# Last stage of a four-layer kernel: centred output weights, a turned output product, and the routing by eight-largest

**Profile.** How to read it: one execution, slowest core, us unless ns; L and a number is a source line. 1 busy time by engine, 2 the same in 40 slices (tenths; PEclk the granted TensorE clock), 3 DMA queues, 4 the chain that set the end, 5 groups by cost and what they waited for, 6 DMA issues and landing times.

```text
span 196.5 us, 3374 instructions; the slowest of 8 cores (190.8 to 196.5 us)
## 1 busy us (share of the span) xinstructions
PE 163.6 (83%) x1155; PEld 129.4 (66%) x1155; DVE 125.2 (64%) x326; ACT 97.2 (49%) x231; POOL 47.7 (24%) x51
## 2 busy tenths in 40 slices
PE   7379699999959999977977886989899988982880
PEld 5258399987848998767966685756565554561750
DVE  0169944965884668793593838486468996347832
ACT  2049436788675666542422146061378787731200
POOL 1005955699002211244342200021000000101011
PEclk9958999999999999997999998799999999999669
DMA  5999880840000000000000000000000000000001
GB/s 140 253 319 258 291 260 28 257 176 2 0 0 0 3 0 0 3 0 0 5 2 0 0 3 0 0 0 2 1 4 3 6 3 4 4 0 0 0 0 55
DMA packets 5716, 10.24 MB, mean 52 GB/s; under 512 B 1852, under 2 KB 3268, under 8 KB 5572
## 3 DMA queue, kind: packets, MB, share of 16 engines
q1 hardware_dynamic: 5412, 8.99, 15.1%
q10 hardware_dynamic: 288, 1.05, 2.0%
HBM read 9.71 MB, written 0.26 MB: 51 GB/s over the span
## 4 chain that ended last, share of the span: by engine, by line
PE 59%; DVE 19%; ACT 7%; issue 6%; DMA 4%; POOL 1%; SPq 0%; POOLq 0%; DVEq 0%; ACTq 0%
PE bank L451 11%; PE bank L512 8%; PE bank L698 5%; DMA xT<-in_xT 4%; PE bank L644 4%; DVE nmax L1309 3%; PE bank L682 3%; PE bank L727 2%; PE bank L482 2%; PE bank L467 2%; DVE sk L1155 2%; PE bank L417 2%; PE bank L434 2%; PE bank L617 2%; PE bank L583 2%
## 5 line engine op out<-in xcount | busy, mean ns | idle before, releaser
L1309 DVE TENSOR_REDUCE nmax<-bank 128x2 f32<-128x512 f32 x32 | 21.7, 688 | 6.5 <-PE bank L644 6.3
L342 POOL TENSOR_TENSOR s_lo<-sq,s_hi 128x256 fp32r<-128x256 f32 x20 | 15.0, 752 | 41.9 <-ACT s_hi L921 41.9
L354 POOL TENSOR_TENSOR ln_rstd<-ln_mv,half 128x2 f32<-128x2 f32 (+1 forms) x8 | 5.2, 650 | 80.0 <-DVE ln_mv L1232 80.0
L512 PE MATMUL bank<-m_hi,s_lo 128*128 128x256 f32 x64 | 20.1, 314 | 5.0 <-ACT s_hi L921 4.1
L887 ACT ACTIVATE eq<-bank,bq_neg 128x256 f32<-128x256 f32 x32 | 15.2, 474 | 15.3 <-PE bank L451 14.6
L921 ACT ACTIVATE s_hi<-sq 128x256 fp32r<-128x256 f32 x32 | 13.0, 413 | 15.6 <-DVE sq L1195 15.4
L1195 DVE TENSOR_TENSOR sq<-sq,bank 128x256 f32<-128x256 f32 x32 | 12.8, 409 | 12.0 <-PE bank L496 12.0
L981 ACT ACTIVATE probs<-bank 128x512 f32<-128x512 f32 x32 | 18.3, 595 | 3.1 <-PE bank L669 2.8
L1168 DVE SCALAR_TENSOR_TENSOR sq<-bank,bq,eq 128x256 f32<-128x256 f32 x32 | 15.2, 479 | 7.2 <-ACT eq L891 7.0
L451 PE MATMUL bank<-xT_hi,wq_lo 128*128 128x256 f32 x64 | 19.3, 302 | 0.0
L512 PE MATMUL bank<-m_lo,s_hi 128*128 128x256 f32 x64 | 18.5, 290 | 0.0
(11 more groups left out here) (192 smaller groups left out, 403.8 us busy)
## 6 DMA issues: line engine op xcount, KB each, us to landing
sq<-in_wqT SPq DMA_DIRECT2D x4, 512.0 KB, 9.7
wo<-in_woT SPq DMA_DIRECT2D x1, 2048.0 KB, 17.0
raw<-in_wqkv SPq DMA_DIRECT2D x1, 768.0 KB, 6.9
raw<-in_win SPq DMA_DIRECT2D x1, 648.0 KB, 8.0
sq<-in_wkT ACTq DMA_DIRECT2D x1, 512.0 KB, 4.7
xT<-in_xT SPq DMA_DIRECT2D x2, 256.0 KB, 8.0
sq<-in_wvT ACTq DMA_DIRECT2D x1, 512.0 KB, 8.4
x<-in_x SPq DMA_DIRECT2D x1, 512.0 KB, 10.2
```

Source lines behind the costliest of these rows:

```text
L342: pool.tensor_tensor(s_lo[:, i % RING, :], sq[:, n, half_tokens(X)], s_hi[:, i % RING, :].bitcast(F32), ALU.subtract).then_inc(s_lo_ready[ ...
L512: mm = pe.matmul(bank_y[X][:, t * D:(t + 1) * D], lhs, rhs, start=n == 0 and m == 0 and t == 0, stop=n == H0 - 1 and m == 2, skip_group_ch ...
L1309: dve.tensor_reduce(nmax[:, u // 4, :, u % 4], bank_s[u % 2][:, :].rearrange("p (t n) -> p t n", t=TPH), AX.X, ALU.max, negate=True).then_ ...
```

**Timings so far.**

| what | before |
|---|---|
| time, median of 3 runs (lowest to highest) | 197.68 us (197.48 to 197.95) |
| profiled execution: its own time, span of its slowest core | 198.62 us, 196.5 us (core 4) |
| spans of the cores 0 to 7, us | 196.3, 194.3, 191.0, 191.8, 196.5, 193.4, 190.8, 191.0 |
| mean granted TensorE clock of the cores 0 to 7 | 0.942, 0.959, 0.982, 0.975, 0.948, 0.958, 0.982, 0.982 |
| busy on core 4: PE, DVE, ACT, POOL | 163.6, 125.2, 97.2, 47.7 us |
| share of the chain that ended last: PE, DVE, ACT, issue, DMA | 59%, 19%, 7%, 6%, 4% |
| core 4, 176.60 to 182.70 us: PE busy, DVE busy, granted clock | 2.42 us, 4.59 us, 1.00 |
| core 4, 182.70 to 188.60 us: PE busy, DVE busy, granted clock | 5.23 us, 3.86 us, 0.52 |

**Computes.**

```python
x = L0_attn_hidden_states                       # (4, 512, 256)
x = _layernorm(x + _L0_attn_ref(x, ...))        # linear attention, 16 heads
x = _layernorm(x + _L0_ffn_ref(x, ...))         # 8 low-rank experts, one picked per token
x = _layernorm(x + _L1_attn_ref(x, ...))        # softmax attention, 16 heads of 16
x = _layernorm(x + _L1_ffn_ref(x, ...))         # the last stage, below

# end of _L1_attn_ref; the context is transposed before it is laid out by rows
ctx = jnp.transpose(ctx, (0, 1, 3, 2)).reshape(B, T, D)
return ctx @ Wo + bo

# _L1_ffn_ref: E = 8 experts, F = 32, rank 16, the 2 best experts of each token
scores = softmax(einsum('bsh,he->bse', x, G))
value, indices = top_k(scores, 2)
w = einsum('bsk,bske->bse', value, one_hot(indices, E))
gated = silu(einsum('bsh,efh->bsef', x, gate_w)) * einsum('bsh,efh->bsef', x, up_w)
out = einsum('bsef,bse,ehf->bsh', gated, w, down_w)
out = out + einsum('bser,bse,ehr->bsh', einsum('bsh,erh->bser', x, lora_A), w, lora_B)
```

**Change tried.**

- The rows of the output weights and the output bias are centred once (their mean over the 256 features is taken off), by seven ScalarE instructions in the projection loop of the first layer (`centre_rows`, at i == 16). The sum that is normalised for tile 1 then has mean zero, as the kept x2 has.
- Of tile 1 the output product is made twice: turned (`out_project_turned`, with the turned residual added by products with the identity), for the experts' products, and by rows, for the statistics and the residual. The turned one isn't scaled by 1/sigma; that factor goes into tanh's scale, the logits, the low-rank part and the hidden values.
- The routing logits get products of their own (`expert_route`, 8 columns); the up products come later.
- The two experts are picked by an eight-largest instruction (`dve.max`) and a match (`match_replace`).
- Residuals of tile 1's attention and of both expert outputs are added by products with the identity, and the statistics and the normalisation read PSUM.
- Both turns of hidden values stand ahead of the first down products; `hid` has a buffer for each tile, `hidT` still one.

```diff
-        x3T_hi, x3T_lo = sb("x3T_hi", [KD, P], F32R), sb("x3T_lo", [KD, P], F32R)
-        th, sg, uw, hid, hidT = sb("th", [E1 * F1]), sb("sg", [E1 * F1]), sb("uw", [E1 * F1]), sb("hid", [3 * P]), sb("hidT", [3, P])
-        rt = {n: sb(f"rt_{n}", [E1]) for n in ("rel", "e", "key1", "pick1", "less", "key2", "both", "w")}
-        rm = {n: sb(f"rm_{n}", [1]) for n in ("max", "sum", "rsum", "kmax1", "max2", "kmax2")}
-
+        x3T_first = sb("x3T_hi", [KD, P], F32R), sb("x3T_lo", [KD, P], F32R)
+        th, sg, uw, hidT = sb("th", [E1 * F1]), sb("sg", [E1 * F1]), sb("uw", [E1 * F1]), sb("hidT", [3, P])
+        rt = {n: sb(f"rt_{n}", [HALVES, E1]) for n in ("top", "rel", "e", "w")}
+        marked = sb("marked", [HALVES, 2 * E1])
+        rm = {n: sb(f"rm_{n}", [HALVES]) for n in ("sum", "rsum", "factor")}
+        half_rstd = sb("half_rstd", [1])
+
+
+        x3T_hi, x3T_lo = ((whole(first), spare_[:, 0, :].rearrange("p (k n) -> p k n", k=KD)) for first, spare_ in zip(x3T_first, (s_hi, s_lo)))
+        hid = [eq[:, 2 * o:2 * o + 2, :].rearrange("p a n -> p (a n)") for o in range(HALVES)]
...
+        N_HOMES, X3T_HOMES, ROUTE_HOME, GATE_HOMES, UP_HOMES, TURN_HOMES, OUT_HOMES = (2, 4), (3, 0), 7, (3, 6), (2, 5), (2, 0), (3, 1)
...
             def keep_x2(X):
 
                 pool.wait_ge(x2_ready, TPH * X + 1)
-                pool.wait_ge(update_in, 32)
+                pool.wait_ge(rows_centred, 3)
                 pool.tensor_tensor(xk[:, X, :], xf[:, TPH * X, :], bo[:, :], ALU.add).then_inc(x2_kept, 1)
 
             pool.memset(ksel[:, :, :, :], 0.0).then_inc(ksel_zeroed, 1)
             pool.memset(half[:, :], -0.5).then_inc(half_ready, 1)
 
+            pool.memset(logits[:, :, E1:], OUT_OF_RANGE).then_inc(route_padded, 1)
+            pool.memset(two[:, :, 2:], OUT_OF_RANGE).then_inc(route_padded, 1)
             pool.memset(bn_all[:, :, 6:8], 0.0).then_inc(bn_padded, 1)
             pool.memset(bn_all[:, :, 8:9], D * LN_EPS).then_inc(bn_padded, 1)
             for c in range(2):
@@ -698,20 +710,40 @@
                     pe.matmul(bank[home][:, :], m_hi[:, 0, 0:P], m_hi[:, 1, :], start=True, stop=True)
 
 
-            HOMES = ((2, 3), (0, 6))
+            def attention_residual():
+
+                take(X3T_HOMES[1])
+                pe.wait_ge(consts_in, 16 * len(CONSTS))
+                pe.wait_ge(x2_kept, 2)
+                for k in range(KD):
+                    pe.matmul(bank[X3T_HOMES[1]][:, k * P:(k + 1) * P], xk[:, 1, k * P:(k + 1) * P], ident[:, :], start=k == 0, stop=False, skip_group_check=True)
+
+            def attention_residual_rows():
+                take(N_HOMES[1])
+                pe.matmul(bank[N_HOMES[1]][:, 0:D], ident[:, :], xk[:, 1, :], start=True, stop=False, skip_group_check=True)
+
+            def out_project_turned():
+
+                pe.wait_ge(cx_ready, 4)
+                for k in range(KD):
+                    for t in range(TPH):
+                        mm = pe.matmul(bank[X3T_HOMES[1]][:, k * P:(k + 1) * P], wo1[:, t, k * P:(k + 1) * P], cx[:, t, P:2 * P], start=False, stop=t == TPH - 1, skip_group_check=True)
+                mm.then_inc(x3T_done, 1)
+                last_read[X3T_HOMES[1]] = (x3T_lo_ready, 2)
 
             def out_project(o):
-                home = HOMES[o][0]
-                take(home)
+                home = N_HOMES[o]
+                if o == 0:
+                    take(home)
                 pe.wait_ge(cx_ready, 2 * o + 2)
-                pe.wait_ge(wo1_in, 16)
+                pe.wait_ge(rows_centred, 3)
                 for t in range(TPH):
-                    mm = pe.matmul(bank[home][:, 0:D], cx[:, t, o * P:(o + 1) * P], wo1[:, t, :], start=t == 0, stop=t == TPH - 1)
+                    mm = pe.matmul(bank[home][:, 0:D], cx[:, t, o * P:(o + 1) * P], wo1[:, t, :], start=o == 0 and t == 0, stop=t == TPH - 1, skip_group_check=o == 1)
                 mm.then_inc(wo_done, 1)
-                last_read[home] = (r3_ready, o + 1)
+                last_read[home] = (r3_ready, 1) if o == 0 else (x3_ready, 2)
 
             def turn_x3(o):
-                home = HOMES[o][1]
+                home = X3T_HOMES[o]
                 take(home)
                 pe.wait_ge(x3_ready, o + 1)
                 turn(xk, o, 1, home).then_inc(x3T_done, 1)
@@ -723,38 +755,43 @@
                 pe.wait_ge(x3T_lo_ready, o + 1)
                 n = 0
                 for k in range(KD):
-                    for lhs, rhs in split_passes(x3T_hi[:, k, :], x3T_lo[:, k, :], win_hi[:, k, cols], win_lo[:, k, cols]):
+                    for lhs, rhs in split_passes(x3T_hi[o][:, k, :], x3T_lo[o][:, k, :], win_hi[:, k, cols], win_lo[:, k, cols]):
                         mm = pe.matmul(bank[home][:, 0:cols.stop - cols.start], lhs, rhs, start=n == 0, stop=n == 3 * KD - 1)
                         n += 1
                 mm.then_inc(done, 1)
 
+            def expert_route(o):
+                expert_in(o, ROUTE_HOME, slice(WA + WB, W1), route_done)
+                last_read[ROUTE_HOME] = (logits_ready, o + 1)
+
+            def expert_gate(o):
+                expert_in(o, GATE_HOMES[o], slice(0, WA), gate_in_done)
+                last_read[GATE_HOMES[o]] = (sg_ready, o + 1)
+
             def expert_up(o):
-
-                expert_in(o, HOMES[o][0], slice(WA, W1), up_in_done)
-                last_read[HOMES[o][0]] = (uw_ready, o + 1)
-
-            def expert_gate(o):
-                expert_in(o, HOMES[o][1], slice(0, WA), gate_in_done)
-                last_read[HOMES[o][1]] = (hid_ready, o + 1)
+                expert_in(o, UP_HOMES[o], slice(WA, WA + WB), up_in_done)
+                last_read[UP_HOMES[o]] = (hid_ready, o + 1)
 
             def turn_hidden(o):
-                home = HOMES[o][0]
+                home = TURN_HOMES[o]
                 take(home)
                 pe.wait_ge(hid_ready, o + 1)
                 for c in range(3):
-                    mm = pe.transpose(bank[home][:, c * P:(c + 1) * P], hid[:, c * P:(c + 1) * P], ident[:, :])
+                    mm = pe.transpose(bank[home][:, c * P:(c + 1) * P], hid[o][:, c * P:(c + 1) * P], ident[:, :])
                 mm.then_inc(hidT_done, 1)
                 last_read[home] = (hidT_ready, o + 1)
 
+            def expert_residual(o):
+                take(OUT_HOMES[o])
+                pe.wait_ge(x3_ready, o + 1)
+                pe.matmul(bank[OUT_HOMES[o]][:, 0:D], ident[:, :], xk[:, o, :], start=True, stop=False, skip_group_check=True)
+
             def expert_out(o):
-                home = HOMES[o][1]
-                take(home)
                 pe.wait_ge(down1_in, 16)
                 pe.wait_ge(hidT_ready, o + 1)
                 for c in range(3):
-                    mm = pe.matmul(bank[home][:, 0:D], hidT[:, c, :], down1[:, c, :], start=c == 0, stop=c == 2)
+                    mm = pe.matmul(bank[OUT_HOMES[o]][:, 0:D], hidT[:, c, :], down1[:, c, :], start=False, stop=c == 2, skip_group_check=True)
                 mm.then_inc(down_done, 1)
-                last_read[home] = (r4_ready, o + 1)
 
 
             pe.wait_ge(ksel_zeroed, 1)
@@ -862,17 +899,25 @@
                     out_project(0)
                 if u == 41:
                     turn_x3(0)
-                if u == 44:
-                    expert_up(0)
-            last_read[6] = (p_ready, US)
+                if u == 42:
+                    attention_residual()
+                    last_read[4], last_read[6] = (p_ready, US - 1), (p_ready, US)
+                if u == 43:
+                    expert_route(0)
+                    attention_residual_rows()
+            last_read[5] = (ct_ready, GS)
             expert_gate(0)
+            out_project_turned()
             out_project(1)
-            turn_x3(1)
+            expert_route(1)
+            expert_up(0)
+            expert_gate(1)
             expert_up(1)
-            expert_gate(1)
             turn_hidden(0)
+            turn_hidden(1)
+            expert_residual(0)
             expert_out(0)
-            turn_hidden(1)
+            expert_residual(1)
             expert_out(1)
 
         @block.scalar
@@ -995,30 +1040,42 @@
                     act.wait_ge(y_done, HALVES * H0)
                 act.activation(ctT[:, :], bank_c[:, 0:TH], ACT.Copy).then_inc(ct_ready, 1)
 
-            HOMES = ((2, 3), (0, 6))
-
             def x3T_out(o):
                 act.wait_ge(x3T_done, o + 1)
-                if o:
-                    act.wait_ge(gate_in_done, o)
-                act.activation(x3T_hi[:, :, :], bank[HOMES[o][1]][:, 0:D].rearrange("p (k n) -> p k n", k=KD), ACT.Copy).then_inc(x3T_hi_ready, 1)
+                act.activation(x3T_hi[o], bank[X3T_HOMES[o]][:, 0:D].rearrange("p (k n) -> p k n", k=KD), ACT.Copy).then_inc(x3T_hi_ready, 1)
 
             def tanh(o):
 
                 act.wait_ge(gate_in_done, o + 1)
                 if o:
                     act.wait_ge(sg_ready, o)
```

(166 more changed lines are left out.)

**Predicted.** The tail behind the last context group was taken as bound by one chain for tile 1. A 2.0 us gain there (2.4 at full clock, 1.6 less at half), against 0.2 us of loop stall, led to 195.8 us, range 194.5 to 197.5.

**After the run.** Run time went down by 0.74%.

The changed kernel took 197.17 us (median of 20 runs, lowest 195.99), the kernel before 199.0 us in 20 runs beside them. The ratio is 0.9926, with a 95% interval of 0.9896 to 0.9955: 0.74% faster. The profiled execution took 197.56 us, its slowest core (core 7) 195.8 us, the other cores 193.2 to 195.1 us, mean granted clock 0.962 to 0.972. The ratios leave out disturbed runs, above all those more than 1.5% above the fastest of their kernel: the medians of the runs kept are 198.1 us before and 196.95 us after, and 197.9 instead of 198.79 us for the kernel before beside the first four experiments.

The account below looks back on a forecast made before the run.

Parts of the forecast that it names:

- 2.0 us gained: Last stage: gain expected between 2.4 us at full clock and that less 1.6 us at half clock.
- the term for these instructions: Projection loop: seven added ScalarE instructions, about 3 us of work, counted as 0.2 us lost.
- at most 1 us of TensorE's stall: Projection loop: copies run only three heads ahead, so TensorE may stall up to 1 us, partly hidden by VectorE's limits.
- The turned product: Last stage: add, statistics, power, normalisation and turn leave tile 1's path; x3T_lo at about 179.2 us, 2.5 us earlier.
- The clock in the last stage: Last stage: TensorE's clock expected between full and half, so a gain of 2.0 us.
- the full 2.4 us: Last stage at full clock: down product ends at 189.7 against 191.64 us, and the 0.42 us add goes; about 2.4 us.
- taken off for the clock: Last stage at half clock: turn 0.85, residual 1.0, first product 2.9 us, so 1.6 us of the gain are gone.
- the hidden values of tile 1: Last stage: behind about 3.4 us of products, tile 1's hidden values estimated at 185.0 instead of 187.05 us.
- forecast with 4.6 us: Last stage, from tile 1's turn: turn 0.5, residual 0.5, product 1.5, copy 0.6, product 1.5 us at full clock.
- What was given back: Last stage: tile 0's down product stands behind tile 1's turn and, by the single hidT, ahead of tile 1's copy.
- The early products: Ahead of the last context turn: early residual and route products push it by 0.4 us, in the adverse case only.
- the adverse case: Whole kernel: full 1 us stall, context turn 0.4 later, low clock, no tail gain: 198.7 us; chance of slower 0.09.

Follow-up runs that it names:

- the first four experiments: Centring block alone in the kernel before: 200.79 us; changed kernel with block spread over seven turns 195.35, without centring 196.11, with TensorE's wait filled by products 196.71.

**Why the prediction was right in direction and wrong in a main term.**

Forecast were 195.8 us from 197.68, 1.9 us or 0.95% less. Measured were 197.17 us against 199.0, ratio 0.9926, 0.74% less; the base of three runs was 1.3 us under the median of the twenty. (The forecast's own terms, 2.0 us gained and 0.2 lost, give 195.9.)

**The main cause.** The kernel is faster because its last stage is shorter, and by only 0.74% because the preparation that was moved to an earlier loop cost the slowest core most of that again. The last stage became about 2.2 us shorter on a typical core (16.08 to 13.83 us from the last cx, the context group that tile 1 needs, to the last normalisation) and 3.4 us on the core that was slowest before (17.2 to 13.8). Against it the projection loop of the first layer, 90 us earlier, became 3.9 us longer on a typical core (47.9 to 51.8 us), by the seven ScalarE instructions that centre the output weights. Put alone into the kernel before they took it from 198.79 to 200.79 us (ratio 1.0139), with a loop of 51.1 us; spread over seven turns in the changed kernel they left the loop at 47.9 us.

**The step that failed** is the term for these instructions, "I count 0.2 us", with at most 1 us of TensorE's stall thought possible. Their length was right (about 3 us estimated, 2.8 measured). What was missed is whom they hold up: not only the s_hi of later turns, but VectorE, which waited 2.37 us for one s_hi (a high part that ScalarE copies) with the normalisation of x1 behind it. TensorE's wait grew from 1.00 to 2.64 us, and then TensorE ran at half clock, which the estimate left out. With the wait filled by eleven other products the clock stayed and the loop took 49.6 us: 1.7 us are the wait, 2.2 the clock. So the term of 0.2 us measured 3.9 us on a typical core, and 2.4 us between the slowest cores of the two profiles (49.4 and 51.8 us).

**Why the kernel still became faster.** The metric is the slowest of 8 cores. Where the changed kernel was measured again, the median core took 193.8 us in both kernels, but the slowest 196.5 before and 195.2 after (medians of the runs). Between the slowest cores of the two profiles 3.4 us are gained in the last stage, 1.1 ahead of it and 0.3 behind it, 2.4 are lost in the loop and 1.7 ahead of the loop, where the start differs as much from core to core: 0.7 us less, 196.5 to 195.8. In the profile before, the slowest two cores carried three stretches of more time than the best ones: 1.5 us in the loop, 1.5 ahead of the last cx and 0.7 or 1.2 in the last stage. After, the loss in the loop falls on all cores, the second is seen on one core and the third on none. That such stretches go with a lower granted clock is seen in the traces (before, 0.942 and 0.948 on the two slowest cores, 0.982 on the three fastest). Why they come on one core and not another isn't settled: they moved when the block was taken out of the loop, as 7 of 8 cores then took about 68.6 us to the last cx instead of 67.2. So 3.9 us regained in the loop were worth only about 1.6 us of time (195.35 against 196.91 us, on two chips; the ratios to the kernel before, 0.9906 and 0.9913, don't separate the two).

**The turned product.** That add, statistics, power, normalisation and turn would leave the path to the experts' products was right: the low part of turned x3 was forecast 2.5 us earlier behind the last cx and came 2.9 us earlier (2.1 us instead of 5.0). The gain of the last stage is shown for its parts together; the turned product, the residuals as products and the new choice of experts weren't tried one by one.

**The clock in the last stage.** It was forecast between full and half. It stayed full: 1.00 from 178 to 190 us, where 5.9 us at 0.52 stood before. The down product of tile 0 took 1.46 us instead of 2.90. So of the forecast the full 2.4 us held and nothing was taken off for the clock. (By its own terms, turn 0.85 for 0.5, residual 1.0 for 0.5 and product 2.9 for 1.5, half clock would have taken 2.2 us off and not 1.6.) Why the clock stayed isn't shown; TensorE was busy 5.73 us of the 6 from 178 to 184 us, where it was 2.51 before. The slowest core gained 3.4 us and not 2.4 for another reason: the hidden values of tile 1 were forecast 8.7 us behind the last cx (185.0 against 176.3) and ended 7.7 us behind it, 1.0 us earlier. From the turn of tile 1 to the end of the last down product, forecast with 4.6 us, it took 4.5.

**What was given back.** The forecast said that the down product of tile 0 would now stand behind tile 1's turn and, by the single hidT, ahead of tile 1's copy. It did: 4.8 us from the start of tile 1's hidden values to the last of its six down products, where the best cores needed 2.9 before (the slowest, at half clock, 4.6). With the old order put back the stretch was 3.5 us, and the kernel took 195.79 (four runs) instead of 196.91 us.

**The early products**, of residual and routing, ahead of the last context turn were named in the adverse case with 0.4 us and left out of the forecast's sum; on cores without a loss of clock the stretch to the last cx grew from 66.8 to 67.2 us in every kernel with the new last stage, and stayed at 66.8 with the centring alone. No run takes these products out, so that they are the cause isn't shown. The new choice of the experts wasn't tried by itself; its match is two records of 0.09 and 0.16 us. That agrees with the Trainium skill, page "VectorE: DVE Perf Modes", section "Two Vector instructions with no wait between them", which counts the match as two instructions.

**What to carry to other kernels.**

Preparation that is moved off the end into an "idle" engine is priced by its longest unbroken stretch against the lookahead of those who wait for that engine, not by its busy time: here 2.8 us in one piece cost 3.9 us of the loop and the same work in seven pieces nothing there. Look for the engine that works in order and needs one result of the delayed one, as it carries the delay to everything behind it. Where the slowest of eight cores counts, look at every core's stages: a loss that falls on all of them can hide behind one that had fallen on the slowest only.

**What the hardware showed that was not expected.**

- A wait of 2.64 us was followed by half clock (granted 0.66 from 90 to 100 us on five cores, 0.83 on the other three); the loop took 51.8 to 52.1 us on the five and 51.1 on the three. With the centring alone in the kernel before, one of eight cores kept the full clock behind a wait of 2.65 us. Behind the wait of 1.00 us at the same place six of eight cores kept it before, and with the wait filled all eight.
- Losses of clock moved between stages when an early stage got shorter: the attention stage took 67.2 us on 7 of 8 cores behind a loop of 51.8 us, and about 68.6 us on 7 of 8 behind a loop of 47.9 us.
- The changed kernel's cores agree within 0.1 us in the last stage (13.8 to 13.9 us), where before they spread from 16.0 to 17.2 us.
